# Softmax denominators as four column tiles of 32 rows, with their inverses moved between partition quarters by small DMAs

**Profile.** The page is one execution under the profiler, slowest core; times in us unless marked ns, Lnnn a source line. Parts: engine busy times, 40 slices in busy tenths (PEclk is TensorE's granted clock), DMA queues, the critical chain, the costliest instruction groups (busy, mean ns, idle before and its releaser), DMA issues.

```text
span 1103.8 us, 15377 instructions
## 1 busy us (share of the span) xinstructions
PE 1016.5 (92%) x5968; PEld 591.3 (54%) x5968; DVE 625.2 (57%) x1066; ACT 550.3 (50%) x782; POOL 566.5 (51%) x475
## 2 busy tenths in 40 slices
PE   4789995799999999999999999999999999999966
PEld 2454553445555654556546565455554666556534
DVE  3765651566455575565754557556575554755342
ACT  2465644245564457444475535654356454554322
POOL 5224322165564666666555647567465645654521
PEclk9999997799999999999999999999999999999977
DMA  3230201000012000011001200000000000000000
GB/s 86 67 111 20 58 1 39 1 1 1 1 67 67 2 1 1 1 39 39 1 1 37 68 1 1 1 1 1 1 2 1 29 1 1 1 1 11 1 1 10
DMA packets 14071, 21.27 MB, mean 19 GB/s; under 512 B 1840, under 2 KB 11664, under 8 KB 13328
## 3 DMA queue, kind: packets, MB, share of 16 engines
q1 hardware_dynamic: 12848, 19.77, 5.9%
q10 hardware_dynamic: 1056, 0.52, 0.2%
q0 software_dynamic: 96, 0.00, 0.1%
HBM read 17.67 MB, written 0.52 MB: 16 GB/s over the span
## 4 chain that ended last, share of the span: by engine, by line
PE 79%; DVE 9%; ACT 7%; issue 2%; POOL 1%; DMA 1%; SPq 0%; DVEq 0%; POOLq 0%; ACTq 0%
PE ps L1924 15%; PE ps L1910 13%; PE ps L1937 4%; PE ps L1889 4%; PE ps L1875 4%; PE ps L1586 3%; PE ps L1913 3%; PE ps L1846 3%; PE ps L1662 2%; PE ps L1723 2%; PE ps L1686 2%; PE ps L1456 2%; ACT xhat L649 2%; PE ps L1643 2%; PE ps L1848 2%
## 5 line engine op out<-in xcount | busy, mean ns | idle before, releaser
L1268 DVE TENSOR_REDUCE mcol<-ps 128x2 f32<-128x1024 f32 x192 | 234.2, 1220 | 149.9 <-PE ps L1889 148.3
L896 ACT ACTIVATE room<-ps 128x1024 f32<-128x1024 f32 x192 | 196.5, 1023 | 189.5 <-PE ps L1913 189.1
L576 POOL TENSOR_TENSOR Psum<-Psum,room 128x1024 f32<-128x1024 f32 x94 | 222.7, 2369 | 32.9 <-ACT room L896 26.6
L1924 PE MATMUL ps<-room,V 128*64 128x512 f32 x768 | 193.9, 605 | 0.0
L1910 PE MATMUL ps<-QK 64*128 64x512 f32 x1152 | 185.6, 427 | 2.2 <-ACT room L896 2.2
L584 POOL TENSOR_TENSOR room<-O_l,spread 128x512 f32<-128x512 f32 x47 | 60.4, 1284 | 211.9 <-ACT O_l L902 172.9
L1910 PEld LDWEIGHTS ps<-QK 64*128 64x128 f32 x1152 | 93.9, 185 | 80.2 <-issue 56.2
L572 POOL TENSOR_TENSOR Psum<-room 128x1024 f32<-128x1024 f32 x48 | 113.9, 2372 | 22.1 <-ACT room L896 22.1
L1924 PEld LDWEIGHTS ps<-room,V 128*64 128x64 f32 x768 | 46.7, 136 | 83.9 <-issue 82.7
L1889 PE MATMUL ps<-QK 64*128 64x512 f32 x384 | 78.4, 401 | 4.9 <-DVE QM L1272 4.1
L1913 PE MATMUL ps<-QM,ones_r 64*128 64x512 f32 x384 | 76.5, 393 | 0.0
(11 more groups left out here) (238 smaller groups left out, 1729.9 us busy)
## 6 DMA issues: line engine op xcount, KB each, us to landing
wraw<-in_w_attn SPq DMA_DIRECT2D x3, 1024.0 KB, 6.1
wx<-in_w_cross SPq DMA_DIRECT2D x3, 1024.0 KB, 7.9
room<-in_w_attn SPq DMA_DIRECT2D x3, 1024.0 KB, 5.9
wc<-in_w_ctx SPq DMA_DIRECT2D x3, 768.0 KB, 5.9
wf<-in_w_ff SPq DMA_DIRECT2D x3, 768.0 KB, 5.9
QK<-hTl SPq DMA_DIRECT2D x32, 64.0 KB, 2.0
wqk<-in_w_qk SPq DMA_DIRECT2D x8, 129.0 KB, 2.2
wf<-in_w SPq DMA_DIRECT2D x1, 768.0 KB, 7.4
```

Source lines behind the costliest of these rows:

```text
L576: ins = pool.tensor_tensor(Psum[:, :, :], Psum[:, :, :], Pt[:, c % 2, s, :, :], ALU.add)
L896: act.activation(Pt[:, c % 2, s, :, :], ps[:, S0:S0 + 2, :], ACT.Exp, scale=SCALE).then_inc(s_exp, 1)
L1268: dve.tensor_reduce(mcol[:, :, t], ps[:, M0:M0 + 2, :], X, ALU.max, negate=True).then_inc(d_max, 1)
L1924: mm = pe.matmul(ps[own, O_BANK, :], V[:, c % 2, s, own], Pt[:, c % 2, s, e, :], start=s == 0, stop=s == TB - 1)
```

**Old kernel.**

| | before |
|---|---|
| median of 3 runs | 1113.31 us |
| the profiled execution: its own time / its span | 1105.52 / 1103.8 us |
| PE busy, of the span | 1016.5 us, 92% |
| DVE / ACT / POOL busy | 57% / 50% / 51% |
| chain that ended last: PE / DVE / ACT | 79% / 9% / 7% |
| PE busy within 800 to 1042 us of the span | 238.13 of 242 us |
| granted clock there / over the span | 1.00 / 0.975 |
| DMAs issued on the SP queue within 648 to 700 us | none |

**Reference program.**

```python
h = layer_norm(x, g1, b1)                       # x: [2, 512, 128]
q, k, v = heads(h @ wq), heads(h @ wk), heads(h @ wv)   # 16 heads of 64
sim = einsum('bhid,bhjd->bhij', q, k) * 64 ** -0.5
attn = softmax(sim, axis=-1)                    # exp(sim - max) / sum over j of exp(sim - max)
x = einsum('bhij,bhjd->bihd', attn, v) @ wo + bo + x
```

**Change tried.** Each head's 512 denominators were computed by a matmul with 64 output rows, all of them alike. Now four matmuls per couple have 32 output rows and 256 columns each: tile j holds half j % 2 of the columns of head j // 2. DVE then turns 256 columns instead of 512 and inverts 128x8 values into `Lr`. The spread needs, in each quarter of the partitions, the inverses of a head's both halves; eight DMAs of 32 partitions x 8 values (1 KB each), issued one after the other by the SP queue, copy them from `Lr` into `Lc`. The spread becomes a function of its own, `spread_inverses(c - 1)`, which waits for all eight and stands in DVE's order behind `q_rest(c + 2)` and ahead of `maxima(c + 1, 3)`. On POOL, `normalise(c - 1)` moves behind the first `key_sum` of couple c. The weight loads of the SP queue are placed between the moves of certain couples.

```diff
@@ sync engine
+            def move_inverses(c):
+                sp.wait_ge(l_rec, c + 1)
+                if c >= 1:
+                    sp.wait_ge(l_spread, c)
+                for j in range(4):
+                    for half in range(2):
+                        first = 64 * (j // 2) + 32 * half
+                        sp.dma_start(Lc[32 * j:32 * j + 32, half * 8:half * 8 + 8], Lr[first:first + 32, :])\
+                          .then_inc(l_moved, 16)
+            for c in range(COUPLES):
+                move_inverses(c)
+                if c == 6:
+                    sp.wait_ge(ff_added, B)
+                    vo_weights(1)
+                    ff_weights(0)
...
@@ GpSimd
                     fill.upto(n + 0.5)
+                    fill.upto(n + 1)
+                    key_sum(c, 1)
                     if c >= 1:
                         normalise(c - 1)
-                    fill.upto(n + 1)
-                    key_sum(c, 1)
@@ VectorE
             def inverse_sums(c):
                 dve.wait_ge(l_ready, c + 1)
-                dve.transpose(Lt, ps[:, X_BANK, :]).then_inc(l_turned, 1)
+                dve.transpose(Lt[:, 0:T // 2], ps[:, X_BANK, 0:T // 2]).then_inc(l_turned, 1)
                 dve.wait_ge(l_turned, c + 1)
-                dve.reciprocal(Lc[:, :], Lt.rearrange("p (n r) -> p n r", r=32)[:, :, 0]).then_inc(l_rec, 1)
-                dve.wait_ge(l_rec, c + 1)
+                if c >= 1:
+                    dve.wait_ge(l_moved, 16 * 8 * c)
+                dve.reciprocal(Lr[:, :], Lt[:, 0:T // 2].rearrange("p (n r) -> p n r", r=32)[:, :, 0])\
+                   .then_inc(l_rec, 1)
+
+            def spread_inverses(c):
+                dve.wait_ge(l_moved, 16 * 8 * (c + 1))
                 if c >= 1:
                     dve.wait_ge(o_norm, c)
                 dve.transpose(spread[:, :].rearrange("p (n r) -> p n r", r=32),
...
                     if c + 2 < COUPLES:
                         q_rest(c + 2)
+                    if c >= 1:
+                        spread_inverses(c - 1)
                     if c + 1 < COUPLES:
                         maxima(c + 1, 3)
...
@@ TensorE
-                if c < COUPLES - 1:
-                    for e in range(2):
-                        mm = pe.matmul(ps[D * e:D * e + D, X_BANK, :], ones_c[:, :], Psum[:, e, :], start=True,
-                                       stop=True)
...
+                parts = (Psum,) if c < COUPLES - 1 else (Psum, Psum_last)
+                for n, part in enumerate(parts):
+                    for j in range(4):
+                        e, half = j // 2, j % 2
+                        mm = pe.matmul(ps[32 * j:32 * j + 32, X_BANK, 0:T // 2], ones_c[:, 0:32],
+                                       part[:, e, half * (T // 2):(half + 1) * (T // 2)],
+                                       start=n == 0, stop=n == len(parts) - 1)
                 mm.then_inc(l_ready, 1)
```

More of the change, by code:

```diff
@@ L144, in decoder_stack_kernel @@
         Lc = sb("Lc", [128, T // 32])
+        Lr = sb("Lr", [128, T // 64])
         spread = sb("spread", [128, T])
@@ L233, in decoder_stack_kernel @@
         p_part, p_sum, l_ready, l_turned = sem("p_part"), sem("p_sum"), sem("l_ready"), sem("l_turned")
-        l_rec, l_spread = sem("l_rec"), sem("l_spread")
+        l_rec, l_moved, l_spread = sem("l_rec"), sem("l_moved"), sem("l_spread")
         o_ready, o_copied, o_norm = sem("o_ready"), sem("o_copied"), sem("o_norm")
@@ L395, in _ @@
             vo_weights(0)
[L396 to L411, removed]
+            def move_inverses(c):
[13 more added lines that the diff above has]
+                    ff_weights(0)
+                if c == 8:
+                    sp.wait_ge(u_ready, B + 2)
+                    cross_weights(1)
+                if c == 16:
+                    sp.wait_ge(w_lo, w_nth(1, PAIRS - 1))
+                    qk_weights(2)
+                if c == 17:
+                    sp.wait_ge(op_ready, nth(1))
+                    vo_weights(2)
+                if c == 22:
+                    sp.wait_ge(ff_added, B + 2)
+                    vectors(2)
+                    ff_weights(1)
+                if c == 24:
+                    sp.wait_ge(u_ready, B + 4)
+                    cross_weights(2)
+                if c == 38:
+                    sp.wait_ge(ff_added, B + 4)
+                    ff_weights(2)
             for b in range(B):
@@ L1380, in _ @@
             inverse_sums(COUPLES - 1)
+            spread_inverses(COUPLES - 1)
             last_normalise()
@@ L1934, in denominators @@
                     pe.wait_ge(v_done, min(c + 2, COUPLES))
-                if c < COUPLES - 1:
-                    for e in range(2):
-                        mm = pe.matmul(ps[D * e:D * e + D, X_BANK, :], ones_c[:, :], Psum[:, e, :], start=True,
-                                       stop=True)
-                else:
-                    pe.wait_ge(p_late, 1)
[L1941 to L1945, removed]
+                if c == COUPLES - 1:
+                    pe.wait_ge(p_late, 1)
+                parts = (Psum,) if c < COUPLES - 1 else (Psum, Psum_last)
[5 more added lines that the diff above has]
+                                       start=n == 0, stop=n == len(parts) - 1)
                 mm.then_inc(l_ready, 1)
```

**Outcome.** Slower: a run takes 20.4% more time than it did.

| | before | after |
|---|---|---|
| median, 4 runs each | 1110.61 us | 1336.93 us |
| ratio, 95% interval | | 1.204, 1.199 to 1.208 |
| the profiled execution: span | 1103.8 us | 1333.4 us |
| PE busy / PE not busy (span less busy) | 1016.5 / 87.3 us | 1092.7 / 240.7 us |
| granted clock, mean | 0.975 | 0.904 |

The changed kernel is 226 us slower. The span grew by 229.6 us: PE was idle for 153.4 us more, and it was busy for 76.2 us more, though its matmuls have no more columns to work through than before (four of 256 where there were two of 512). Both have to be explained. The page of the profile after: engines, then PE's busy tenths and its granted clock in 40 slices, then the shares of the chain that ended last.

The account below looks back on a forecast made before the run. PE, busy 238 of 242 us in fixed order, was taken as the bound. About 92 us of added waits less 2 us saved where there is slack gave +90 us: 1203 us, range 1155 to 1250 us.

Parts of the forecast that it names:

- price of a wait: In PE's fixed order: waits of 2 to 3 us are not won back; PE waits the difference, about 92 us in all.
- The gain on TensorE: Denominators on PE: four half-width tiles side by side take 0.43 us instead of 0.86 per couple, worth 20 us.
- The path through the SP queue: Denominators to `turn_max`, through eight copies, spread and fourth maxima: 9.2 us, against 7.63 us before in one couple.
- The waits before the turned maxima: PE at `turn_max`: waits for the longer path of the inverses, about 92 us in all over the couples.
- The waits at the output projections: PE at the output projections, waiting for normalised outputs: the prediction named no such wait and gave no size.
- The order without the copies: Spread ahead of the fourth maxima: counted only within the copies' path; no separate cost given for the new order.
- The clock: PE late in the pipeline: taken at full granted clock; no term for a lower clock behind waits.
- strongest way to the other side: SP queue: small copies issue and land within about 3 us, leaving 1093 us; faster by over 0.5% had chance 0.06.

**Why the prediction was wrong.**

The change made the kernel 226 us slower (1110.6 to 1336.9 us). The prediction had the direction and the path, but its time was 1203 us, with 1250 us as the upper end. The step that failed most is its price of a wait: it took each wait at its own length and had no term for the clock of the work behind it.

The main cause is a chain in VectorE's fixed order. The inverses leave through eight copies issued one after the other, the spread waits for the last, and the fourth maxima of the next couple stand behind the spread; TensorE needs them to go on. With the copies left out the kernel took 1123.5 us, so they cost 213 us. With all copies kept and only the spread (and with it the normalisation) placed behind the maxima, it took 1152.5 us: 184 us of the loss are not the price of the copies but of what stood behind them. The waits for the fourth maxima fell from 128.0 to 1.6 us in that run, and those for the normalised outputs stayed (21.2 and 21.9 us), so the gain is the spread's.

Step by step:

- **The gain on TensorE: mis-sized.** The prediction took 0.43 us per couple, 20 us in all, from half the columns on four tiles side by side; in its sum this counted for 2 us only, as the waits would swallow the rest. The tiles alone gave 4.3 us (1106.7 against 1111.05 us), and 9.8 us between the profiled executions of the two, whose granted clocks were alike (0.976 and 0.975). The stretch from the first weighted block to the end of the second shrank by 0.14 us, not 0.43: the weight loads of the 32-column tiles waited for the matmuls ahead of them, and so did the loads behind. The Trainium skill ("TensorE: Matmul & The Clock Gate", The mechanism, What overlaps and what doesn't, in the part on packing) says that a load overlaps matmuls in flight only where its row group differs, and all tiles here span all rows. The trace agrees for the change of tile width, with 0.81 us idle ahead of the loads. It differs for loads of the same width, which came 0.48 us behind those of the block ahead, under its matmuls; there the measurement decides.
- **The path through the SP queue: right in kind, a little short.** The prediction had 9.2 us from the denominators to the turned maxima: 1.3 us to the inverses, 5.8 us to the last landing at a pace of 0.53 us, and 2.1 us for the spread and the maxima. In 23 of 46 couples it took 9.4 us. The pace was 0.63 us, which adds 0.6 us over seven issues. But the last landing came 1.74 us after its issue in the median couple and not 2.0 us, and the spread and the maxima took 1.9 us and not 2.1, so that the errors nearly cancelled. In 17 couples it took 9.8 to 11.6 us. In one of 10.5 us, the inverses took 1.8 us, the copies 6.8 us with a last landing of 2.4 us, and the rest 1.9 us. What made the others of the 17 longer was not followed up. The waits before the turned maxima came to 128 us instead of 92. Before the change, four copies of 64 KB had been issued in 2.53 us, which is the pace that the copies of 1 KB kept; the prediction went below it on account of single issues of 0.42 us elsewhere.
- **The waits at the output projections: missed.** In the first couple of five groups, TensorE waits for the last normalised outputs, not for the maxima: 21.2 us, and 5.6 us more than before at the end of the kernel. The prediction followed one consumer of the inverses and not the other.
- **The order without the copies: missed.** The spread ahead of the fourth maxima and the normalisation behind a key sum cost time even with nothing to wait for: 1123.5 us against 1106.7 us with the old order, 17 us. The waits for the maxima went from 1.6 to 11.2 us, those for the normalised outputs from none to 10.4 us.
- **The clock: this is the step that failed most.** The prediction took a wait at its own length, and said only that waits are not won back. They cost more than their length: behind idle stretches of 3 to 5 us the granted clock fell towards 1.2 GHz (0.55 in the 6.8 us behind one of them), and the next two weighted blocks took 3.53 us instead of 1.94. TensorE was busy 76 us longer with no more columns to work through. The prediction's sum had nothing for this. That this is real time, and not a shadow of the waiting, was shown by adding 239 useless matmuls into the waits: the kernel became 43 us faster. The whole price of the clock was not isolated; 43 us is what filling a part of the waits gave back. By busy time it is about 86 us (1092.7 us against 1006.4 us with the tiles alone), an estimate, since busy time of overlapping matmuls is modelled, and since the profiled execution of the tiles alone was the fastest of its kernel, 11 us below the median.

So the loss, in profiled spans, is 153 us of idle time and 76 us of busy time. The prediction had 92 us of the first, and of the second nothing. Its strongest way to the other side was that the copies return within 3 us; in the median couple they took 6.1 us from the first issue to the last landing.

**What to carry to other kernels.**

A transfer of a few bytes is priced by the number of issues and one landing: here 0.63 us for each copy, and 1.7 us for the last landing in the median (3.2 us at most). Before its latency is called hidden, look at what stands behind its consumer in the engine's fixed order; moving the consumer gave back 184 us here with all eight copies kept, more than halving the copies did (168 us). And where TensorE is nearly always busy, count a wait of some microseconds at more than its length, as the matmuls behind it run at the lower clock.

**What the runs showed of the hardware.**

- Copies of 32 partitions x 32 bytes on the SP queue were issued 0.63 us apart, the pace of copies of 64 KB (four in 2.53 us), and landed 1.6 to 3.2 us after their issue (median 1.7).
- Half the columns on twice the column tiles shortened two fp32 weighted blocks with the denominators between them from 2.80 to 2.66 us, where half of the denominators' 0.86 us would have been 0.43 us. Ahead of loads of another tile width the weight loads stood idle for 0.81 and 0.41 us, ahead of those of the same width for 0.29 us.
- With TensorE idle for 4.2 us the granted clock of the next 6.8 us was 0.55; work that nobody uses, put into such waits, made the kernel 43 us faster.
- Half the copies cost 46 us over none, all of them 213 us: TensorE's waits before the turned maxima were 33 and 128 us, and its mean granted clock 0.952 and 0.904.
